# Two multiplications of a feed-forward pair in the other order, and a later load of the selector

**Trace summary.** How to read it: one execution, slowest core, us unless ns; L and a number is a source line. 1 busy time by engine, 2 the same in 40 slices (tenths; PEclk the granted TensorE clock), 3 DMA queues, 4 the chain that set the end, 5 groups by cost and what they waited for, 6 DMA issues and landing times.

```text
span 285.1 us, 4509 instructions; the slowest of 8 cores (280.9 to 285.1 us)
## 1 busy us (share of the span) xinstructions
PE 244.0 (86%) x1398; PEld 195.0 (68%) x1398; DVE 186.7 (65%) x490; ACT 146.6 (51%) x297; POOL 138.6 (49%) x124
## 2 busy tenths in 40 slices
PE   8598989774475876988999999995899999899995
PEld 6486877652131424754856999994898988798894
DVE  2627466547999978999997464355486673965223
ACT  1446554695354883587942644542942356414440
POOL 2005865339844567439740455462235537620651
PEclk9969997997959586699999999999599999999999
DMA  3842951054242460533200000000000000000001
GB/s 75 297 113 58 274 207 43 2 129 131 75 110 78 103 159 37 110 93 95 75 0 0 3 2 0 0 3 0 0 2 0 3 0 2 2 0 0 2 0 37
DMA packets 9511, 16.55 MB, mean 58 GB/s; under 512 B 1288, under 2 KB 2832, under 8 KB 9360
## 3 DMA queue, kind: packets, MB, share of 16 engines
q1 hardware_dynamic: 9488, 16.27, 20.7%
HBM read 15.94 MB, written 0.33 MB: 57 GB/s over the span
## 4 chain that ended last, share of the span: by engine, by line
PE 54%; DVE 17%; issue 9%; DMA 8%; ACT 6%; POOL 5%; SPq 0%; ACTq 0%; DVEq 0%; POOLq 0%
PE y L749 14%; PE flow L674 9%; PE flow L675 8%; PE flow L676 8%; DVE decay L1149 7%; DMA bc_sb<-bc_dram 5%; PE misc L727 3%; DVE scan L1156 3%; POOL scan L1244 2%; DMA stage<-split_dram 2%; POOL val L1235 2%; ACT decay L963 1%; PE m_c L798 1%; PE misc L674 1%; PE m_c L690 1%
## 5 line engine op out<-in xcount | busy, mean ns | idle before, releaser
L1235 POOL TENSOR_TENSOR val<-val,spread_w 128x512 f32<-128x512 f32 x56 | 71.8, 1289 | 68.4 <-ACT spread_w L880 50.4
L674 PE MATMUL flow<-xt_hi,w_hi 128*128 128x256 f32 x240 | 80.0, 333 | 2.6 <-DVE val L1076 1.5
L676 PE MATMUL flow<-xt_hi,w_lo 128*128 128x256 f32 x240 | 69.3, 289 | 0.0
L675 PE MATMUL flow<-xt_lo,w_hi 128*128 128x256 f32 x240 | 69.2, 289 | 0.0
L1076 DVE TENSOR_TENSOR val<-val,flow 128x512 f32<-128x512 f32 x56 | 38.2, 686 | 46.5 <-POOL val L1235 33.0
L749 PE MATMUL y<-val,w_down 128*128 128x256 f32 x240 | 61.2, 382 | 0.9 <-DVE val L1076 0.7
L674 PEld LDWEIGHTS flow<-xt_hi,w_hi 128*128 128x128 f32 x240 | 47.6, 198 | 8.1 <-issue 3.2
L1244 POOL TENSOR_TENSOR scan<-dtu,bc_sb 128x512 f32<-128x512 f32 x32 | 40.0, 1272 | 20.4 <-PE m_c L798 10.6
L798 PE MATMUL m_c<-scan,const 128*128 128x512 f32 x64 | 39.4, 731 | 11.9 <-DVE scan L1156 11.9
L675 PEld LDWEIGHTS flow<-xt_lo,w_hi 128*128 128x128 f32 x240 | 47.5, 198 | 1.1 <-issue 0.5
L676 PEld LDWEIGHTS flow<-xt_hi,w_lo 128*128 128x128 f32 x240 | 47.1, 196 | 0.0
(11 more groups left out here) (150 smaller groups left out, 291.3 us busy)
## 6 DMA issues: line engine op xcount, KB each, us to landing
bc_sb<-bc_dram SPq DMA_DIRECT2D x32, 256.0 KB, 3.8
stage<-split_dram SPq DMA_DIRECT2D x15, 256.0 KB, 5.0
w_down<-down_dram SPq DMA_DIRECT2D x1, 1152.0 KB, 8.9
w_down<-down_dram SPq DMA_DIRECT2D x1, 768.0 KB, 9.0
sel<-sel_dram SPq DMA_DIRECT2D x1, 288.0 KB, 6.8
stage<-split_dram SPq DMA_DIRECT2D x1, 264.0 KB, 6.4
proj<-proj_dram SPq DMA_DIRECT2D x1, 257.5 KB, 4.6
x<-x_dram SPq DMA_DIRECT2D x2, 128.0 KB, 4.8
```

What stands on the lines that cost most here:

```text
L674: nc.tensor.matmul(out, w[0], xs[0], start=True, stop=False)
L675: nc.tensor.matmul(out, w[0], xs[1], start=False, stop=False)
L676: return nc.tensor.matmul(out, w[1], xs[0], start=False, stop=True)
L1235: tt(v, v, spread_of(s), ALU.mult).then_inc(cb_pool, 1)
```

**Old kernel.**

| | before |
|---|---|
| time, median of 3 (range) | 286.32 us (285.5 to 286.45) |
| the profiled execution: its time, its span | 286.92 us, 285.1 us |
| spans of the cores | 280.9 to 285.1 us |
| TensorE, busy | 244.0 us (86%) |
| VectorE, busy | 186.7 us (65%) |
| ScalarE, busy | 146.6 us (51%) |
| GpSimd, busy | 138.6 us (49%) |
| chain that ended last | PE 54%, DVE 17%, issue 9%, DMA 8%, ACT 6%, POOL 5% |

**Task.**

```python
x = x + 0.5 * L0_ffn(layernorm(x))    # 8 experts, hidden 192, top 2
x = x + mamba(layernorm(x))           # a scan over the sequence, 16 states
x = x + 0.5 * L0_ffn(layernorm(x))
x = x + 0.5 * L1_ffn(layernorm(x))    # 8 experts and a shared one, hidden 256, top 2
x = x + L1_attn(layernorm(x))         # Fourier projections and a running sum
x = x + 0.5 * L1_ffn(layernorm(x))

def _L0_ffn_ref(x, Wr, W1, W2, W3):
    ...
    h = jnp.einsum('nc,ech->neh', xf, W1)
    g = jnp.einsum('nc,ech->neh', xf, W3)
    y = jnp.einsum('neh,ehc->nec', jax.nn.silu(h) * g, W2)
    out = jnp.einsum('nec,ne->nc', y, comb)
```

**Modification.** For a pair with routing weights the gate multiplication `ac` comes first, as soon as SiLU and the gate product are done, and the multiplication `cb` by the spread weights comes second; `down` waits for `cb`. The shared pair, without routing weights, is as before. The selector's load moves behind those of the second and third chunk of weights, and the second span's `x` behind the second chunk. `PLAN` holds other places for all steps.

```diff
-        kinds = ["uh"] + ["cb"] * ((layer, k) != (1, SHARED_PAIR)) + ["ug", "ac", "down"]
+        kinds = ["uh", "ug", "ac"] + ["cb"] * ((layer, k) != (1, SHARED_PAIR)) + ["down"]
...
             load_chunk(0)
+            sp.dma_start(router_bias[:, 1, :], bias_dram.partition_broadcast(P)).then_inc(bias_loaded, 16)
+            load_chunk(1)
             load_x(1)
-            sp.dma_start(router_bias[:, 1, :], bias_dram.partition_broadcast(P)).then_inc(bias_loaded, 16)
+            load_chunk(2)
             sp.dma_start(sel[:, :], sel_dram).then_inc(sel_loaded, 16)
-            for j in range(1, STAGES):
-                load_chunk(j)
+            load_chunk(3)
...
                     if s.first:
                         pe.wait_ge(down1_loaded if s.layer else down0_loaded, 16)
-                    pe.wait_ge(act_done, s.b + 1)
+                    if s.scaled:
+                        by_pool, number = s.scaled
+                        pe.wait_ge(cb_pool if by_pool else cb_dve, number)
+                    else:
+                        pe.wait_ge(act_done, s.b + 1)
...
                 elif k == "ac":
                     v = val[:, s.b % VAL_RING, :, :]
+                    dve.wait_ge(silu_done, s.b + 1)
+                    dve.wait_ge(g_full, s.b + 1)
                     if s.scaled:
-                        by_pool, number = s.scaled
-                        dve.wait_ge(cb_pool if by_pool else cb_dve, number)
-                        dve.wait_ge(g_full, s.b + 1)
                         tt(v, v, two(flow_ps[s.bank]), ALU.mult).then_inc(act_done, 1)
                     else:
-                        dve.wait_ge(silu_done, s.b + 1)
-                        dve.wait_ge(g_full, s.b + 1)
                         stt(v, v, 0.5, two(flow_ps[s.bank]), ALU.mult, ALU.mult).then_inc(act_done, 1)
...
                 elif k == "cb" and s.by_pool:
                     v = val[:, s.b % VAL_RING, :, :]
-                    pool.wait_ge(silu_done, s.b + 1)
+                    pool.wait_ge(act_done, s.b + 1)
                     pool.wait_ge(spread_full, s.spread_no)
                     tt(v, v, spread_of(s), ALU.mult).then_inc(cb_pool, 1)
```

More of the change, by code:

```diff
@@ L66 @@
 PLAN = {
[29 rows of a table removed]
[L96 to L100, removed]
[6 rows of a table removed]
-    "pairs": (21, 29, 49, 35, 53, 58, 32, 36, 52, 47, 68, 76, 45, 57, 66, 73, 77, 83, 62, 74, 90, 87, 96, 102,
[21 rows of a table removed]
-    "warm": (0, 1, 2, 4, 7, 8, 10, 12, 16, 24, 38, 42, 147, 199),
[29 rows of a table added]
+    "split": (10, 9, 17, 11, 19, 23, 12, 22, 29, 13, 45, 47, 14, 59, 61, 35, 64, 73, 36, 75, 79, 41, 86, 89,
+        110, 94, 108, 115, 98, 114, 118, 130, 165, 179, 172, 167, 183, 175, 239, 237, 247, 240,
+        291, 283),
+    "setup": (70, 491, 500, 495, 505, 503),
+    "warm": (0, 1, 2, 3, 4, 5, 6, 38, 48, 53, 55, 136, 191, 198),
+    "spread": (52, 54, 63, 62, 66, 67, 78, 74, 83, 81, 105, 101, 128, 127, 132, 129, 150, 143, 153, 145, 164,
[6 rows of a table added]
+    "pairs": (28, 25, 30, 34, 60, 80, 40, 43, 50, 58, 68, 82, 42, 49, 65, 69, 87, 84, 72, 77, 85, 90, 99, 107,
[21 rows of a table added]
 }
@@ L420, in number @@
             s.buf, s.spread_no = uses[s.b]
-        if s.kind == "ac":
+        if s.kind in ("ac", "down"):
             s.scaled = None if (s.layer, s.k) == (1, SHARED_PAIR) else scaled[s.b]
@@ L1066, in _ @@
                     v = val[:, s.b % VAL_RING, :, :]
-                    dve.wait_ge(silu_done, s.b + 1)
+                    dve.wait_ge(act_done, s.b + 1)
                     dve.wait_ge(spread_full, s.spread_no)
```

**Forecast.** It took TensorE as the fullest engine though not everywhere, with time to win mostly where the first call's pairs wait; 286.3 - 3 - 0.4 + 0.4 gave about 283.3 us, range 279.5 to 287.2.

**Outcome.** New time over old: 1.0074, so slower.

| | before | changed |
|---|---|---|
| time, median of 14 runs each | 286.32 us | 288.23 us |
| changed against before | | 1.0074, 95% interval 1.0053 to 1.0096 |
| the profiled execution: its time, its span | 286.92 us, 285.1 us | 288.01 us, 286.2 us |

The change makes the kernel 0.7% slower. The forecast was 283.3 us, and faster. The ratio leaves out three executions of the kernel before and one of the changed kernel that ran in a slower state.

What follows compares the result with a forecast made beforehand.

Steps and rivals of the forecast that it cites:

- VectorE's first gate multiplications come free of the router: First call: gate products' banks come free without router and spread; VectorE had idled 6.37 us before the first, at 22.74.
- A third of VectorE's waits for GpSimd at the start, 3 us of 9.0, reaches the end through an earlier first call: First call: of VectorE's waits of 6.37 and 2.64 us, about a third, 3 us, comes off the total time.
- After the start the change is worth fractions of a microsecond, 0.4 us won and 0.4 lost: Later calls: banks freed earlier win a fraction of a microsecond, 0.4 us in the sum, against 0.4 us charged at the tail.
- A call may end up to 1.3 us later, 0.4 us at the tail: Call ends: 686 + 1,289 ns instead of 686 between last gate and down product; mostly covered, 0.4 us charged.
- The strongest way to the other side: First and last stage: four exposed call ends, stalled value buffers, early gain lost to weight splitting; 288.8 us; slower 0.21.

Runs made afterwards that it cites:

- the pocket filled: Changed kernel with 20 extra bf16 products of zeros put between the third call's spread products; 287.01 us, 1.0042 of before.
- the pocket in the kernel before: Kernel before with two state sums moved from the third call's spread products to behind the next up product; 288.57 us, 1.0065 of before.

**Why the prediction was wrong.**

The main cause of the measured outcome: in the mean of its cores the changed kernel is 2.6 us ahead when the mamba result of the first span is added to `x`, and gives back 3.2 us after it. Of that loss, the part that decides the time is a fall of TensorE's clock to the lower of its two levels, 1.2 GHz, near 130 us on four of eight cores. There the new plan sets five spread products (those that spread the routing weights) of the third call close together; they share one PSUM bank, TensorE waits 2.5 us in three pieces for ScalarE to empty it, and the clock falls within the last of them or shortly after. All eight cores have these waits; why only four fall is not shown. On the slowest core the stretch from the mamba result to the end of the third call takes 41.4 us, on cores without the fall 38.7 to 38.8, in the kernel before 37.9. With twenty products of zeros, whose results nobody reads, put between those spread products, with a wait for the bank that they write and nothing else changed, the fall was gone on all eight cores and the kernel took 287.0 us instead of 288.2. With two state sums (products that add up the states of the scan) moved out of the same place in the kernel before, the clock fell on six cores and the time went from 286.3 to 288.6 us.

- **VectorE's first gate multiplications come free of the router: right.** The first ran at 15.6 us instead of 22.7.
- **A third of VectorE's waits for GpSimd at the start, 3 us of 9.0, reaches the end through an earlier first call: this step failed.** The first call's result was added at 37.5 us in the mean of the cores, before at 37.7. The waits were VectorE's, and TensorE got no time out of them: on the slowest cores it is busy 34.2 us of the first 40, before 34.3. The down products now wait for GpSimd, and GpSimd still waits for the spread weights (its first multiplication starts at 20.7 us in the mean, before at 20.1), so the first down product starts at 23.9 us instead of 22.3. The wait for the router had only moved from ahead of the gate multiplication to behind it. With the loads put back in their old order the first call's result came at 37.7 us, with the order of the multiplications alone changed at 39.0. The 2.6 us that were won by the mamba result are near the forecast in size, but that is luck: with the first call's end unmoved, they arise between it and the mamba result, where the new plan has other places for the mamba steps; that was read from the traces, not tried alone.
- **After the start the change is worth fractions of a microsecond, 0.4 us won and 0.4 lost: failed.** From the mamba result on the cores lose 3.2 us in the mean, of which 0.9 goes with the clock's fall (39.6 us up to the end of the third call in the mean of all cores, 38.75 on those without it). The forecast left the clock out and took the new places for harmless. As the time is that of the slowest of eight cores, a fall on four is enough.
- **A call may end up to 1.3 us later, 0.4 us at the tail: right, as far as seen, that the new plan hides it.** From the moment at which the bank of the down products is emptied for the last call but one to that for the last took 19.8 us, as before. With the order alone changed and all else in the old places, the kernel took 19.7 us more in all.
- **The strongest way to the other side was 288.8 us,** by exposed call ends and full value buffers. That it lies near what came is luck: the down products waited only 1.4 us for GpSimd, and ScalarE's waits for a value buffer to come free grew from 5.2 us to 6.2. Exposed down products on a larger scale, 7.6 us, came only with the order changed alone.

What remains open: with the pocket filled the kernel still took 0.7 us more than before. Over its ten executions its cores are no slower than before in the mean (spans of 282.3 us, for 282.6 in the kernel before on the same chip and 283.7 in the changed kernel), but the slowest of them is slower, at 285.1 us for 284.4, and the time lies 2.15 us above the slowest span, in the other kernels 1.8. In the traces every core of the changed kernel loses 0.8 us in the middle stretch even where the clock stays up, and in the stretch after the third call the cores take 133.9 us for 132.4 in the mean. A part of the latter may again be the clock: worked out from the granted clock of the windows, it is low for 7.7 us between 186 and 212 us in the mean of the cores, before for 6.0. On the slowest cores these are 6.7 us in both kernels; there TensorE is busy 125.2 us after the third call, before 125.8, and idle 8.5 us instead of 7.2. Among the new waits are 0.9 us for the low half of the transposed input ahead of an up product and 0.4 us for GpSimd ahead of a down product. That was read from the traces and not isolated.

The Trainium skill, in "TensorE: Matmul & The Clock Gate", Part 1, says that the gated clock of 1.2 GHz is the default and activity releases it, and that the watching does not start anew with a kernel. The traces agree with the first: by 140 us the clock of the changed kernel was back at 1.00 on every core, after TensorE had been fully busy. The second would explain why the same program falls on four cores and not on the other four; that cores differ is shown here (four fell, four did not), the reason is not.

**What to carry to other kernels.**

Swapping two steps of a chain frees what the first one held, but it shortens nothing if the last step still waits for the same input: ask what releases the step that the consumer waits for. When a schedule is laid anew, look for stretches in which products that share one bank stand close together, and put work between them; waits of 2.5 us, in pieces, went with a fall of the clock that cost up to 2.6 us on the core that sets the time, while 1.9 us at the same place in the kernel before cost nothing. And judge a kernel on eight cores by the cores one by one: a mean hides what only some of them suffer.

**What the runs showed of the hardware.**

No wait of TensorE at the place where the clock fell was longer than 1.26 us: the three pieces, 0.82, 0.38 and 1.26 us, with short products between them, are the same on all eight cores of the changed kernel. On the slowest core the clock fell within the third piece, on another 1.3 us after it, and on four it did not fall. In the kernel before, pieces of 1.11, 0.40 and 0.41 us in the same place left the clock at 1.00. So on the same chip, in the same execution and with the same waits, some cores fall and others do not: four of eight in the changed kernel, five with the loads of before, six with the pocket in the kernel before, none with the pocket filled, each in one profiled execution. The Trainium skill, in "TensorE: Matmul & The Clock Gate", section "A second HAM failure mode: psum-queue depth-cycling", tells of a kernel whose TensorE idles for short moments between groups of products often enough that the clock goes to and fro; the traces here agree in the short idle moments, which are waits for a bank, but show one fall at this place and no going to and fro. And products of zeros held the clock up: twenty of them, 2.7 us of TensorE in the records, kept 1.00 on all eight cores from 116 to 188 us.
